# Taking six unread matmuls per group out of the attention stage

## The diff under test

In the attention stage, TensorE no longer issues the six matmuls after the second running sum of a step, in each of the 16 steps that have an attention half. The first stage keeps its four per group.

```diff
                     gate_up(n - 1, 1 - u, 0)
                 if attend:
                     running_sums(m + 1, 0, 1)
-                    keep_warm(6)
                 if settle:
                     gate_up(n - 1, 1 - u, 1)
                 if attend:
```

## The computation

```python
x = x + 0.5 * ffn(layernorm(x), ...)
x = x + attn(layernorm(x), W_attn, b_attn, W_proj, b_proj)
x = x + 0.5 * ffn(layernorm(x), ...)

# attn: 16 heads of 8, feature map elu(x) + 1 on q and k, scan over the 256 positions of a sequence
kv = kv + kt[..., :, None] * vt[..., None, :]
ksum = ksum + kt
y = einsum('bhi,bhij->bhj', qt, kv) / (einsum('bhi,bhi->bh', qt, ksum)[..., None] + EPS)
return y @ W_proj + b_proj

# ffn: 8 experts of width 352, two per token, plus a shared one of width 176
top_v, top_i = top_k(x @ gate_w, 2)
combine = scatter(softmax(top_v))
d = einsum('tei,eih->teh', silu(g) * u, Wd)
return einsum('te,teh->th', combine, d) + silu(x @ Sg) * (x @ Su) @ Sd
```

## The kernel as it stood

| | before |
|---|---|
| time, median of 3 | 1343.68 us (1342.93 to 1346.83) |
| profiled execution, its own time | 1346.7 us |
| its span in the profile | 1345.0 us |
| mean granted TensorE clock | 0.899 |
| TensorE matmul busy | 1013.4 us (75%) |
| VectorE busy | 946.3 us (70%) |
| GpSimd busy | 840.0 us (62%) |
| ScalarE busy | 665.8 us (50%) |

### Profiler output for the unedited kernel

The page is one execution under the profiler, slowest core; times in us unless marked ns, Lnnn a source line. Parts: engine busy times, 40 slices in busy tenths (PEclk is TensorE's granted clock), DMA queues, the critical chain, the costliest instruction groups (busy, mean ns, idle before and its releaser), DMA issues. The chain is left out here.

```text
span 1345.0 us, 31846 instructions
## 1 busy us (share of the span) xinstructions
PE 1013.4 (75%) x8972; PEld 754.0 (56%) x8973; DVE 946.3 (70%) x2439; ACT 665.8 (50%) x1459; POOL 840.0 (62%) x876
## 2 busy tenths in 40 slices
PE   2655655999999827787878887888853999999940
PEld 1433335888888714454444454444432888888840
DVE  6778673666666637688888888888874566666647
ACT  5456542555555522445555554554431455555535
POOL 3567672777777724366677777777635477777750
PEclk9789796999999958789899999999985899999975
DMA  9311132222222110011000110100003222222229
GB/s 276 79 44 52 45 80 57 78 73 76 75 75 76 44 63 16 16 32 32 31 31 31 33 46 31 35 20 21 19 17 69 70 78 75 74 74 77 71 71 318
DMA packets 103321, 86.79 MB, mean 65 GB/s; under 512 B 13717, under 2 KB 95055, under 8 KB 103278
## 3 DMA queue, kind: packets, MB, share of 16 engines
q1 hardware_dynamic: 85870, 52.41, 14.6%
q0 software_dynamic: 17408, 33.87, 7.7%
HBM read 45.01 MB, written 43.30 MB: 66 GB/s over the span
## 5 line engine op out<-in xcount | busy, mean ns | idle before, releaser
L471 POOL DMA_INDIRECT expert_results<-ey,eidx x288 | 286.6, 995 | 79.4 <-issue 78.9
L463 POOL DMA_INDIRECT routed_rows<-row,idx x256 | 250.3, 978 | 73.6 <-issue 70.5
L1055 DVE SCALAR_TENSOR_TENSOR ehT<-eh,ehT 128x768 f16<-128x768 f32 x144 | 138.0, 958 | 162.5 <-ACT ehT L654 162.5
L771 PE MATMUL PSUM<-eT,WGU 128*128 128x256 f16 x864 | 237.7, 275 | 0.0
L772 PE MATMUL PSUM<-eT,WGU 128*128 128x256 f16 x864 | 237.5, 275 | 0.0
L773 PE MATMUL PSUM<-eT,WGU 128*128 128x256 f16 x864 | 237.4, 275 | 0.0
L649 ACT ACTIVATE esil<-PSUM 128x768 f32<-128x768 f32 x144 | 116.8, 811 | 243.4 <-PE PSUM L773 243.4
L874 PE MATMUL PSUM<-space,upto 128*128 128x320 f32 (+1 forms) x384 | 171.5, 563 | 13.2 <-DVE prod L1269 13.2
L771 PE MATMUL PSUM<-WD,ehT 128*128 x864 | 159.2, 220 | 17.0 <-issue 10.1
L773 PE MATMUL PSUM<-WD,ehT 128*128 x864 | 157.5, 220 | 0.0
L772 PE MATMUL PSUM<-WD,ehT 128*128 x864 | 157.4, 220 | 0.0
(11 more groups left out here) (192 smaller groups left out, 2446.7 us busy)
## 6 DMA issues: line engine op xcount, KB each, us to landing
xe<-routed_rows SPq DMA_DIRECT2D x144, 130.0 KB
space<-expert_results SPq DMA_DIRECT2D x64, 256.0 KB, 3.2
expert_results<-ey,eidx POOLq DMA_INDIRECT x288
X<-in_L_attn_x_dram SPq DMA_DIRECT2D x16, 256.0 KB, 4.7
routed_rows<-row,idx POOLq DMA_INDIRECT x256, 2.3
out_dram<-X SPq DMA_DIRECT2D x16, 256.0 KB, 4.5
routed_rows<-pad_rows SPq DMA_DIRECT2D x24, 130.0 KB
space<-in_L_ffn_Wg_dram SPq DMA_DIRECT2D x1, 1408.0 KB, 8.7
```

The costliest lines, as they stand in the source:

```text
L463: pool.indirect_dma_start(routed, bass.IndirectOffsetOnAxis(ap=idx[u][:, k, j:j + 1], axis=0), row[u][:, j, :], None).then_inc(s_scattered ...
L471: pool.indirect_dma_start(result, bass.IndirectOffsetOnAxis(ap=eidx[u][:, h:h + 1], axis=0), ey[u][:, h, :], None, bounds_check=K * T - 1, ...
L771: pe.matmul(dst, a[0], b[0], start=start, stop=False)
L1055: return dve.scalar_tensor_tensor(out=dst, in0=src, scalar=float(2 ** scale), in1=high, op0=ALU.mult, op1=ALU.subtract)
```

## Timing with the edit

The edit cost 0.56% of the run time.

Without the six matmuls the kernel takes 1352.98 us, against 1344.72 us for the kernel before run beside it (medians of 14 runs each): a ratio of 1.0056, with a 95% interval of 1.0042 to 1.0070. It became slower by about 8 us.

The account below looks back on a forecast made before the run. VectorE was taken to bound the attention stage's step. To 1344 us, with nothing won directly, a late running sum at the low clock added 0.55 us times 13, about 7 us, giving 1351 us, range 1340 to 1364.

Parts of the forecast that it names:

- the 1.30 us taken off TensorE win nothing directly: Attention stage, ahead of the up product: the 1.30 us only lengthen TensorE's wait for VectorE's hidden product, winning nothing directly.
- the stretch of 1.87 us would grow to 3.2 us and be followed by the low level, on the third sum: TensorE's idle stretch ahead of the up product grows to about 3.2 us; low clock then hits the running sum behind it.
- The size of the term: Low clock on the running sum at 794.50: a third to a half of 1.62 us, 0.55 us times 13, about 7 us.
- VectorE alone bounds a step: Attention stage: VectorE bounds the 30.97 us step, going from piece to piece with short gaps, and sets the pace.
- The rival, that VectorE's wait of 1.24 us for the first sum: Low stretch moves off that sum: 1.24 us back in 13 steps, 16 us, ending at 1328 us; chance of faster 0.13.

## Review

### Why the prediction was right, and where its account was wrong

The forecast was 1351 us with a range of 1340 to 1364, slower with a chance of 0.57. Measured were 1352.98 us, and 0.56% slower (0.42 to 0.70%). The direction and the cause (an idle stretch, the low clock behind it, a late running sum) came as forecast. That the size came so near is in part luck, since two steps of its sum erred in opposite directions.

- **The main cause.** Taking the six unread matmuls out leaves TensorE idle for 2.94 us where it was idle for 1.87 us, the granted clock falls to its low level (1.2 GHz) behind that, and the third of the four running sums of a step takes up to 3.68 us instead of 2.17. VectorE waits up to 1.82 us for it instead of 0.32, and the step takes 31.8 us instead of 30.9. In the middle 11 steps of the profiled executions this came in 1 step before and in 10 after, and they took 340.73 and 348.98 us. That is 8.25 us, and the medians differ by 8.26 us; that the two agree so closely is chance, as each profile is of one execution and leaves out the steps at the ends of the stage. With the six matmuls put back inside the idle stretch, behind the gate products, the ratio to before was 1.0016 (0.9997 to 1.0035) and, timed again, 1.0001 (0.9984 to 1.0019), and again 1 of the 11 steps was late. So it is not their place in the order, nor that the next products start earlier, but the idleness.
- **That the 1.30 us taken off TensorE win nothing directly** was right: behind the gate products, the up product waits for VectorE's hidden values in both kernels, 1.87 us before and 2.94 us after.
- **That the stretch of 1.87 us would grow to 3.2 us and be followed by the low level, on the third sum,** was right in kind; it grew to 2.94 us, and in 10 of 11 steps the sum was late. The Trainium skill, "TensorE: Matmul & The Clock Gate", Part 1, says that the array's clock follows how busy the engine has lately been and has an idle level of 1.2 GHz and a busy one of 2.4 GHz; the granted clock here agrees, with 0.56 over the slow sum after the change and 1.00 over the same sum before.
- **The size of the term** was 0.55 us a step, a third of 1.62 us, times 13 steps, 7 us. Both parts were off. The 1.62 us were called the price of a sum wholly at the low level, but the slow sum they were read from ran in part at full clock (granted 0.55 over its 3.79 us); sums with a granted clock of 0.50 took 4.05 us, 1.9 us more than 2.17. And the low stretch seldom missed the sum: over the 11 steps VectorE's waits for it grew from 5.09 to 16.05 us, which is 1.00 us a step. Had each of these waits been paid in full, 13 steps would have cost about 13 us (an estimate from these figures). They weren't: the 11 steps grew by 8.25 us, 0.75 us a step. A late step is longer by about 0.97 us, whether the wait grew by 0.8 or by 1.5 us (30.86 us is the mean of the 10 steps before without a late sum, 31.84 us that of the 10 after with one).
- **The step of the prediction that failed: that VectorE alone bounds a step,** so that each of its waits counts. GpSimd is in the loop. It makes the tokens' low parts, outer products and additions one after another, issues eight scatters, and ends with an outer product. A small VectorE operation on the variances that starts between 0.54 us ahead of that product and its end is done only 0.04 us or so behind it: in one step before it took 1.64 us and ended at 789.72, with GpSimd's product ending at 789.67, and without a product beside it it takes 0.17 us. With the third sum late, VectorE's operation `shT` (the low parts of the shared expert's hidden values) starts just behind a GpSimd operation and takes 2.21 us instead of 1.21. The features behind it are late, and GpSimd waits 1.76 us for them, while its addition, which now has no `shT` beside it, got shorter by 0.98 us (1.27, not 2.25). GpSimd's wait is 1.75 or 1.76 us in each of the 10 late steps, which fits that `shT` is held until GpSimd's own operation is over, whenever it started. A late sum thus costs one amount, about 1 us, over a wide range: with the six matmuls moved to another gap of the step the waits ran from 1.17 to 2.33 us, and the steps were 31.8 to 32.0 us long throughout. Past that it costs more: one wait of 3.41 us, in the run with ten matmuls added ahead of the sum, came with a step of 32.93 us. The Trainium skill, "SBUF — State Buffer", section "Who interferes with whom", says that a VectorE instruction with two inputs in SBUF and a GpSimd instruction that reads SBUF exclude one another, and the later one waits. The pairs here fit it: `shT` took 1.21 us when it started ahead of GpSimd's addition, which then took 2.25, and 2.21 us when it started behind GpSimd's `row`. No run took one of the partners away, so that they hold each other up is read from the traces and not tested by an edit.
- **The rival, that VectorE's wait of 1.24 us for the first sum could come back and give 16 us,** was a consequence of the same wrong step. With the six unread matmuls moved into the gap ahead of that sum it took 2.10 us and the wait was gone, and still the kernel took 1356.23 us, 1.0079 (1.0062 to 1.0096) of before: VectorE spent the time in the operation on the variances (up to 2.75 us) and came no sooner to the product on its second running sum: 15.3 us behind the step's reciprocal, as after the change, where it had waited 0.6 to 1.9 us for the first. Added to the kernel before, with its own six kept, such matmuls raised the granted clock to 0.96 and made it slower, 1.0037 (1.0019 to 1.0054), since TensorE was sooner done and its idle stretch ahead of the third sum grew to 2.61 us.
- **That lateness and not the low clock as such is what costs:** with ten unread matmuls ahead of the third sum, which itself ran at full clock in 2.10 us, the kernel took 1357.36 us, 1.0075 (1.0050 to 1.0100).

What stays open is what decides whether an idle stretch of 1.3 to 2.9 us is followed by the low level. Before, with 1.60 to 2.04 us ahead of the third sum, it was not; after the change it was in three middle steps with 1.72 to 1.90 us. With three matmuls kept, two steps with 2.56 and 2.80 us were spared and one with 1.29 us was not. The length alone doesn't tell it, and no run was made for it. Between executions the stages ahead of the change, and the first step of the attention stage (33.5, 32.1, 31.2 or 30.9 us), also vary by some microseconds with no link to the edits. Two profiled executions of the kernel with the six put back inside the idle stretch took 1351.78 and 1340.38 us, and their 11 steps 340.72 and 341.00 us. One profile's span is therefore a poor measure of 8 us.

### What to carry to other kernels

Matmuls that nobody reads can earn their place, but only where the work behind the idle stretch is on the path: here the same six were worth 8 us ahead of one running sum, won nothing ahead of another, and made the kernel slower when added at the second place. The mean granted clock isn't the measure (0.96 was slower than 0.95); ask which piece the low stretch hits, and what that piece holds up.

A wait that an engine shows isn't time that the kernel loses. Look for where the engine would stand still instead: an operation far longer than its size asks for, which ends together with another engine's, is a wait in disguise.

### What the runs showed of the hardware

- The low level comes after short idle stretches: before, those of 2.27 to 2.31 us ahead of the first sum were followed by it in 9 of 10 middle steps. After the change a stretch of 1.72 us was followed by it too, with the fall about 2 us behind the end of the stretch (granted clock 1.00 over 758 to 760 us, 0.77 over 760 to 762, 0.50 over 762 to 764).
- A VectorE operation on 128 x 8 elements (`var`) takes 0.17 us alone, and took 0.22 to 2.75 us beside GpSimd's outer product, by how early it started. In the attention stages of all eight profiles, each one in work while GpSimd's outer product of 2.2 us was running ended 0.04 us or so behind it.
- The same VectorE operation on 88 x 1024 elements took 1.21 us when it started ahead of GpSimd's addition and up to 2.21 us when it started behind GpSimd's `row`. The addition on 128 x 512 took 2.25 us in the first case and 1.27 in the second.
